# A ring of three places of two token tiles, in place of two, for the rows scattered to the experts

### Which function is being tuned?

```python
x = L0_attn_x
xn = _layernorm(x, axis=-1)
x = x + _L0_attn_ref(xn, ...) + _L0_ffn_ref(xn, ...)
xn = _layernorm(x, axis=-1)
x = x + _L1_attn_ref(xn, ...) + _L1_ffn_ref(xn, ...)

# in _L1_ffn_ref
scores = jax.nn.softmax(xf @ Wg.T, axis=-1)
expert_weights, expert_indices = jax.lax.top_k(scores, K)
expert_weights = expert_weights / expert_weights.sum(-1, keepdims=True)
gates = (jax.nn.one_hot(expert_indices, E, dtype=xf.dtype) * expert_weights[..., None]).sum(axis=1)
h1 = _lora_in(xf, W1, b1, A1, B1)
h3 = _lora_in(xf, W3, b3, A3, B3)
g = jax.nn.silu(h1) * h3
y_e = _lora_out(g, W2, b2, A2, B2)
y = jnp.einsum('te,ted->td', gates, y_e)
```

### What was edited?

The ring has three places of two tiles each. Two of them lie where the ring lay; the third lies in the first 8 KB (per partition) of the buffer `u`, which held the rows of the first sequence of the dense layer's output until the first attention stage had transposed them. The load of the third place waits for these transposes. Loads and scatters count per place instead of per tile.

```diff
-RINGS = 4
+RINGS = 3
...
-            "u": sb("u", [P, NB, TPB, DIM]),
         }
+        keep["u_at"] = -(-nc.sbuf_base // 32) * 32
+        keep["u"] = sb("u", [P, NB, TPB, DIM])
...
-    keep["ring"] = Room(nc, at + 16 * 1024, 9 * 1024).take("ring", [P, RINGS, TOPK * ROW])
+    keep["ring"] = [Room(nc, at + 16 * 1024 + 4128 * i, 4128).take(f"ring{i}", [P, 2, TOPK * ROW]) for i in range(2)]
+    keep["ring"].append(Room(nc, *old["rows"]).take("ring2", [P, 2, TOPK * ROW]))
...
+    old["rows"] = (keep["u_at"], 8 * 1024)
...
-        ring_in = [sem(f"ring_in{i}") for i in range(RINGS // 2)]
+        ring_in = [sem(f"ring_in{i}") for i in range(RINGS)]
...
-                i, pair = 2 * n % RINGS, slice(2 * n * P, (2 * n + 2) * P)
-                if 2 * n >= RINGS:
-                    for at in (i, i + 1):
-                        sp.wait_ge(moved[at], 32 * (2 * n // RINGS))
-                sp.dma_start(ring[:, i:i + 2, :], scr["xn1"][pair].rearrange("(t p) k d -> p t (k d)", p=P)
-                             ).then_inc(ring_in[i // 2], 16)
+                i, pair = n % RINGS, slice(2 * n * P, (2 * n + 2) * P)
+                if n >= RINGS:
+                    sp.wait_ge(moved[i], 2 * 16 * TOPK * (n // RINGS))
+                elif n == RINGS - 1:
+                    sp.wait_ge(t_done, T_AT[("UT", TPB // 2 - 1)] + 1)
+                sp.dma_start(ring[i][:], scr["xn1"][pair].rearrange("(t p) k d -> p t (k d)", p=P)
+                             ).then_inc(ring_in[i], 16)
...
-                pool.wait_ge(ring_in[n % RINGS // 2], 16 * (n // RINGS + 1))
+                i = n // 2 % RINGS
+                pool.wait_ge(ring_in[i], 16 * (n // 2 // RINGS + 1))
                 for k in range(TOPK):
                     nc.gpsimd.indirect_dma_start(out=scr["xs"], out_offset=index(k, n),
-                                                 in_=ring[:, n % RINGS, k * ROW:(k + 1) * ROW],
-                                                 in_offset=None, bounds_check=SLOTS - 1).then_inc(moved[n % RINGS], 16)
+                                                 in_=ring[i][:, n % 2, k * ROW:(k + 1) * ROW],
+                                                 in_offset=None, bounds_check=SLOTS - 1).then_inc(moved[i], 16)
...
+def moved_in_all(i):
+    return 2 * 16 * TOPK * len(range(i, TILES // 2, RINGS))
...
-                        sp.wait_ge(keep["moved"][i], 16 * TOPK * TILES // RINGS)
+                        sp.wait_ge(keep["moved"][i], moved_in_all(i))
...
-                    hold(pool, loader_held, keep["moved"][i], 16 * TOPK * TILES // RINGS)
+                    hold(pool, loader_held, keep["moved"][i], moved_in_all(i))
```

### Where does the old version spend its time?

One profiled execution on the slowest core, in us unless ns is written; L12 is line 12 of the kernel. 1 busy time (PEld: TensorE's weight loads), 2 busy tenths in 40 slices (PEclk: granted clock), 3 DMA queues, 4 the chain that ended last, 5 costly groups with the idle time before them and its releaser, 6 DMA issues.

```text
span 1100.2 us, 20434 instructions
## 1 busy us (share of the span) xinstructions
PE 1053.0 (96%) x6338; PEld 913.0 (83%) x6338; DVE 781.5 (71%) x1741; ACT 393.8 (36%) x770; POOL 432.7 (39%) x416
## 2 busy tenths in 40 slices
PE   5999999999999998999987999999999999999995
PEld 3899989999999998867765788888888888878774
DVE  5688787888787768766734777777777777754755
ACT  2636363555445454432210232322322322432310
POOL 2845553554446423037665000101001000188886
PEclk9999999999999999899998999999999999999998
DMA  9264573556366446416675456424355251355556
GB/s 273 99 211 132 177 243 119 173 139 237 109 216 189 148 160 194 122 64 193 210 211 157 162 192 207 157 99 146 114 182 188 72 180 54 111 98 88 69 96 143
DMA packets 113588, 168.61 MB, mean 153 GB/s; under 512 B 17104, under 2 KB 87376, under 8 KB 113360
## 3 DMA queue, kind: packets, MB, share of 16 engines
q1 hardware_dynamic: 93136, 120.09, 35.2%
q0 software_dynamic: 20352, 47.23, 15.7%
HBM read 96.14 MB, written 71.14 MB: 152 GB/s over the span
## 4 chain that ended last, share of the span: by engine, by line
PE 81%; DVE 5%; DMA 5%; issue 5%; POOL 3%; DVEq 0%; POOLq 0%; SPq 0%
PE wide L549 20%; PE wide L1912 17%; PE bank L549 12%; PE bank L1912 9%; PE wide L1410 4%; PE bank L1937 3%; POOL slot_rows_scratch L1359 3%; DMA slot_rows_scratch<-ring,slot 2%; DMA ring<-xn_scratch 2%; PE bank L1410 2%; PE bank L640 1%; PE bank L1905 1%; PE wide L1470 1%; PE wide L1483 1%; PE wide L1494 1%
## 5 line engine op out<-in xcount | busy, mean ns | idle before, releaser
L1912 PE MATMUL wide<-expert_ring,xsT 128*128 x642 | 170.5, 401 | 2.9 <-DVE xsT L2001 2.1
L1912 PEld LDWEIGHTS wide<-expert_ring,xsT 128*128 128x128 f32 x642 | 113.3, 188 | 23.2 <-issue 3.7
L1970 ACT ACTIVATE gsT<-bank 128x512 fp32r<-128x512 f32 x71 | 42.6, 601 | 242.1 <-PE bank L1937 242.1
L1795 POOL DMA_DIRECT2D expert_ring<-experts_scratch x24 | 17.3, 720 | 262.6 <-issue 134.9
L2013 DVE TENSOR_TENSOR slots_h<-wide,expert_bias 128x512 f32<-128x512 f32 x71 | 49.1, 692 | 67.7 <-PE wide L1912 67.5
L1359 POOL DMA_INDIRECT slot_rows_scratch<-ring,slot x64 | 67.2, 1049 | 66.7 <-DVE slot L1746 31.7
L532 POOL TENSOR_TENSOR folded_matrix<-fold,folded_matrix 128x512 fp32r<-128x512 f32 x48 | 64.0, 1341 | 42.9 <-ACT folded_matrix L726 40.1
L549 PE MATMUL wide<-xnT,w 128*128 128x512 f32 x234 | 60.3, 399 | 0.0
L1912 PEld LDWEIGHTS bank<-expert_ring,gsT 128*128 128x128 f32 x432 | 56.1, 189 | 3.5 <-issue 0.3
L529 POOL TENSOR_TENSOR rsa<-vea,half 128x1 f32<-128x1 f32 x32 | 21.3, 666 | 94.9 <-DVE vea L908 93.8
L549 PE MATMUL wide<-xnT,pT 128*128 128x512 f32 (+2 forms) x288 | 58.5, 348 | 0.0
(11 more groups left out here) (284 smaller groups left out, 2584.1 us busy)
## 6 DMA issues: line engine op xcount, KB each, us to landing
experts_scratch<-folded_matrix SPq DMA_DIRECT2D x24, 1024.0 KB, 5.1
expert_ring<-experts_scratch POOLq DMA_DIRECT2D x24, 1024.0 KB, 6.0
raw<-in_expert_weights SPq DMA_DIRECT2D x24, 512.0 KB, 7.3
xs_ring<-slot_rows_scratch SPq DMA_DIRECT2D x71, 128.5 KB, 2.3
slot_results_scratch<-ys_ring SPq DMA_DIRECT2D x71, 128.0 KB, 2.1
slot_rows_scratch<-zeros SPq DMA_DIRECT2D x23, 385.5 KB, 7.2
ring<-xn_scratch SPq DMA_DIRECT2D x16, 514.0 KB
xn_scratch<-u SPq DMA_DIRECT2D x16, 512.0 KB, 6.9
```

Source lines behind the costliest of these rows:

```text
L1912: ins = mm(o, parts[i], moving, start=(first and q == 0), stop=(last and q == 2))
L1970: return nc.scalar.activation(o, i, ACT.Copy)
```

### How long did it take before?

| | before |
|---|---|
| median of the timed runs | 1101.35 us |
| the profiled execution's own time | 1101.88 us |
| its span in the profile | 1100.2 us |
| TensorE matmuls busy (PE) | 1053.0 us, 96% |
| VectorE busy (DVE) | 781.5 us, 71% |
| GpSimd busy (POOL) | 432.7 us, 39% |
| scatters, L1359 | 64, 67.2 us busy on GpSimd, 66.7 us idle before them |
| loads of the ring | 16, 514.0 KB each |
| mean granted TensorE clock | 0.987 |
| TensorE busy from 590 to 610 us | 12.60 of 20 us, granted clock 0.83 |
| DMA engines busy, 530 to 560 us | 0.72 of their time |

### What happened to the run time?

Faster: a run takes 1.1% less time than it did.

The changed kernel takes 1090.28 us (median of four runs, 1089.54 to 1092.09) against 1102.11 us for the kernel before in the same comparison (1100.79 to 1103.55): a ratio of 0.989 with a 95% interval of 0.9877 to 0.9902. The profiled executions have spans of 1100.2 us before and 1087.9 us after, 12.3 us apart.

What follows compares the result with a forecast made beforehand. TensorE was taken to set the time nearly everywhere, the change acting in one of its few gaps. Gains of 5.2 + 1.6 + 3.0 = 9.8 us at most, 7 us taken, gave 1094.3 us, range 1090.5 to 1100.5 us.

Steps and rivals of the forecast that it cites:

- GpSimd would lose most of its 17.6 us: GpSimd's seven waits for the ring's loads, 17.6 us together, should mostly go, as a third place lets loads start earlier.
- the deeper ring would not drown in DMA traffic: Load and scatter traffic was not expected to be DMA-limited; the opposite case was 1104 us, slower by over 0.2% given 0.06.
- 5.2 + 1.6 + 3.0 = 9.8 us at most: Most TensorE could win around the experts' start: rows wait, late VectorE result and slow products; 7 us of it taken.
- its wait for the experts' rows: TensorE's idle 5.24 us before the experts' first transpose, counted as 5.2 us to win.
- one wait for VectorE: TensorE's 1.55 us wait at 585.85 us for a VectorE result made late by GpSimd, counted as 1.6 us.
- The 3.0 us hoped for from a shorter gap: TensorE's slow products after the rows gap: about 1.5 us back in the first eight, as much in the next group.
- win 1.5 us by an estimate: In the group after the first eight products behind the gap, a shorter gap gives back about 1.5 us, by estimate.
- the variance at 572.63 us: VectorE's variance, ahead of GpSimd's last three tiles, taken as fixed; six scatters from there put the last issue about 581 us.
- The other side: Deeper queues on limited DMA engines only delay weight loads and stores; experts start 3 us later, 1104 us; slower outcome 0.06.

### Why was the prediction right in its direction and wrong in its size?

**The main cause.** With two places, the loads of the rows to be scattered started too late, and GpSimd stood 17.6 us waiting for them; with three it stood 2.4 us. That moved two things at once: the last scatter was issued 13.2 us earlier (578.35 instead of 591.55 us), and the roots of the layer norm, which stand between the scatters in GpSimd's list, came earlier (one of them at 548.23 instead of 556.82 us). VectorE waits for these roots and TensorE for VectorE, so TensorE also came to the experts earlier. The kernel became 11.8 us faster. With three places, but every load held back as with two, the time was 0.9998 of that before (0.9984 to 1.0012): nothing else of the change moves it beyond that. With two places and the later loads left out it was 0.9861 of that before, with no wait for the ring left.

**That GpSimd would lose most of its 17.6 us, and that the deeper ring would not drown in DMA traffic: right.** It lost 15.2 us. The DMA engines were busy 0.69 of the stretch of the scatters; with the loads left out, 0.44, and that stretch shortened only from 97.5 to 94.8 us.

**The step that failed: "That is 5.2 + 1.6 + 3.0 = 9.8 us at most."** This was to be all that TensorE could win: its wait for the experts' rows, one wait for VectorE, and slow products behind the gap. The forecast took 7 us of it; the measured 11.8 us are more than the sum itself. It counted, of TensorE's waits for VectorE, only the last one of 1.55 us, and so held TensorE's arrival at the experts nearly fixed. Three more waits upstream, of 1.45, 2.92 and 0.78 us, hung on the same late roots, and the products behind the longest ran slowly: eight of them took 1.92 us against 1.05 us. All of it went. Measured by the start times of the same products, TensorE gained 9.6 us between the first scatter and the end of the attention stage: 1.7, 3.3 and 0.9 us at the three waits, 1.7 us over the slow products and 2.0 us from there to the last block of output products, the 1.55 us wait among them.

**Two of the terms that were counted came smaller.** The wait for the experts' rows shrank by 2.85 us and not by 5.2 us, since TensorE was there 10.2 us sooner. The 3.0 us hoped for from a shorter gap did not come at all. The first eight products after the gap took 2.64 us instead of 3.37, but the next 18 took 6.10 us instead of 4.48. For these the prediction had hoped to win 1.5 us by an estimate, yet before the change they already ran at a granted clock of 1.00 (from 601 us on), so there was nothing to give back. With the short waits between them, this cost 0.9 us. So the span's gain of 12.3 us is 0.6 us from before the first scatter, 9.6 us in the attention stage, 2.85 us at the rows, less 0.9 us after them, and 0.2 us later. That the forecast range was missed by only 0.2 us is luck: the counted terms brought 3.5 us (2.85 and 1.55, less 0.9), and what the sum left out brought the other 8.8 us.

**Why both parts were needed.** The experts begin when both TensorE and their rows are there, so whichever is later sets the time. With three places and the roots late in the list, the rows were there without a wait, but TensorE lost 8.8 us in the attention stage, and the time was 0.9969 of that before. With two places and the roots early, TensorE lost nothing there and then stood 18.60 us for the rows: 1.002. Of what was tried, only the two kernels in which GpSimd's scatters no longer wait much for the ring, with the roots left where they were in its list, moved both. The prediction had also taken as fixed the variance at 572.63 us that the last scatters stand behind in GpSimd's list. It came 8.4 us earlier, at 564.24 us, as the products of TensorE that lead to it began 8.3 us earlier (560.84 instead of 569.15 us) without the waits for late roots: a circle through three engines, which the loads of the ring had slowed.

**The other side, that deeper queues only delay other transfers: wrong.** No loss from it shows on TensorE; the experts' first products began 13.2 us earlier (588.72 instead of 601.92 us).

The Trainium skill, page "Perfetto Trace Analysis", section "Optimization Strategy", says that the same gap repeating on the engine that should be saturated can mean that there is not enough room for the next tile. GpSimd, busy 39% of the span, is not such an engine; still the trace shows the same for it: its seven waits of together 17.6 us became four of 2.4 us with one more place.

### What carries over to other kernels?

When an engine with an ordered list is freed from a wait, look for everything else in that list: who waits for each of those units, and who waits for those in turn. Sum all the waits of the main engine over the whole stretch whose releaser leads back to that list, not only the last one, and treat no time of another engine as fixed if that engine waits for the list too. Where two chains meet, work out both arrivals: a gain on one alone may be worth nothing, as the early roots with two places were.

### What was not expected of the hardware?

A shorter gap of TensorE was not followed by less time at the low clock. The list of stretches (us, busy time and count of PE, PEld, DVE, ACT and POOL, then granted clock, DMA share and GB/s) shows it, before:

```profile
595.00:600.00 5.00, 3.31 (x8) 2.48 (x9) 3.64 (x12) 0.38 (x1) 1.27 (x2) 0.50 0.58 160
600.00:605.00 5.00, 4.20 (x18) 3.00 (x18) 2.97 (x9) 0.62 (x2) 3.08 (x5) 0.98 0.18 29
```

and after:

```profile
585.00:590.00 5.00, 3.91 (x12) 2.46 (x11) 3.16 (x11) 0.38 (x1) 2.05 (x4) 0.55 0.08 26
590.00:595.00 5.00, 4.82 (x16) 3.44 (x15) 3.05 (x6) 0.63 (x1) 2.55 (x5) 0.76 0.95 308
```

A clock of 0.50 is the lower level, 1.2 of 2.4 GHz. After an idle gap of 5.24 us (before) and 2.39 us (after) TensorE ran at it for some microseconds; in the second case it fell only after the gap, during the eight products at 584.33 us. Read in steps of 1 us, it was granted 0.50 from 594 to 600 us before and from 586 to 592 us after; of these six us TensorE worked 3.3 us before and 4.9 us after, so that less of the slow time fell into the gap. With three places and the roots late in GpSimd's list, with no wait for the experts' rows but waits of 3.17 and 0.57 us soon after them, 18 products took 6.73 us. The 8 and the 18 products behind the gap together took 7.85 us (3.37 and 4.48) before and 8.74 us (2.64 and 6.10) after: a gap less than half as long was no cheaper in slow products. Nor does the length of a gap alone decide: with three places and the roots late, a wait of 3.60 us in the attention stage was followed by products at a granted clock of 1.00, while before the change the wait of 2.92 us there was followed by eight products that took 1.92 instead of 1.05 us (granted clock 0.73 from 560 to 565 us). Why the low level fell where it did, these runs do not settle.
